# Late queries against early keys as scaled queries times a state, and the expert weight pieces split two steps earlier

## The edit

The block of late queries and early keys is taken out of `exponents`, `scores`, `mix` and `heads`, which now hold two heads' two diagonal blocks in one bank of 512 columns. In its place, once a batch, GpSimd scales the early keys (`weighted_keys`), TensorE multiplies them by the values into a state for each head and spreads the factors of the late queries (`keys_and_factors`), VectorE masks the state and scales the queries (`late_factors`), and one product for each half of the heads adds the result in `heads`. The factors come from two more exponentials and a small store and load ahead of attention, and ScalarE keeps a copy of the late queries while loading. In the shared steps, piece n-3 is split in step n instead of n-5, so in steps 6 to 29 instead of 8 to 31, and VectorE's half of it stands behind the routing work of the step.

```diff
+            def weighted_keys(b, slot):                              # GpSimd
+                wait_from(pool, state_done, b - 1)
+                nc.gpsimd.tensor_tensor(kd[:, slot].unsqueeze(1), v_ext[:, at(TPB * b), :, 0:DH],
+                                        ea[:, at(NH * b, NH)].unsqueeze(1).unsqueeze(3).broadcast_to([P, 1, NH, DH]),
+                                        ALU.mult).then_inc(kd_ready, 1)
...
             def finish(b, u, i):
+                if within(b, -1, B):
+                    weighted_keys(b + 1, 1 - u)
                 if within(b, 2, B):
                     scale(b - 2, u)
                     residual(b - 2, u)
...
-                nc.scalar.activation(decay[:, q], ps[:, 2 * q:2 * q + 2, 0:3 * P], ACT.Exp).then_inc(decay_ready, 1)
+                nc.scalar.activation(decay[:, q], ps[:, q], ACT.Exp).then_inc(decay_ready, 1)
...
-                if not isinstance(n, int) or n >= 8:
-                    piece_high(n - 5, 1 - p, i - 3 + p)
+                if not isinstance(n, int) or 6 <= n < PIECES + 3:
+                    piece_high(n - 3, 1 - p, i - 2 + p)
...
-                nc.vector.scalar_tensor_tensor(cmat[:, pair, j], ps[:, 4 + j, 0:3 * P], QK_SCALE, decay[:, q, j],
+                nc.vector.scalar_tensor_tensor(cmat[:, pair], ps[:, 4 + pair % 2], QK_SCALE, decay[:, pair % 2],
                                                ALU.mult, ALU.mult).then_inc(c_ready, 1)
+            def late_factors(b):                                     # VectorE, behind the mix of pair 2
+                dve.wait_ge(state_done, b + 1)
+                nc.vector.tensor_tensor(st[:], ps[:, 2, 0:C * HPC * VW].rearrange("p (c n) -> p c n", c=C),
+                                        own[:].unsqueeze(1).broadcast_to([P, C, HPC * VW]), ALU.mult)
+                nc.vector.tensor_tensor(qd[:].rearrange("p c q -> p (c q)").unsqueeze(1), q_late[:, at(q_tile(b))],
+                                        ps[:, 3, 0:C * P].unsqueeze(1), ALU.mult).then_inc(late_ready, 1)
...
                 for j in range(2):                                   # exponents
                     h = 2 * pair + j
-                    nc.tensor.matmul(bank[:, 0:S], a_rows[:, u, h, 0:P], m_rows[:, u, h, :], ...)
-                    nc.tensor.matmul(bank[:, S:S + P], a_rows[:, u, h, P:S], m_rows[:, u, h, P:S], ...)
-                    for k in (0, 2):
-                        last = nc.tensor.matmul(bank[:, P * k:P * (k + 1)], ident_b[:], causal[:], ...)
+                    for t in range(TPB):
+                        nc.tensor.matmul(ps[:, q, S * j + P * t:S * j + P * (t + 1)], a_rows[:, u, h, P * t:P * (t + 1)],
+                                         m_rows[:, u, h, P * t:P * (t + 1)], ...)
+                nc.tensor.matmul(ps[:, q], ident_b[:], causal[:].rearrange("p k s -> p (k s)"), ...)
...
                 for j in range(2):                                   # scores
                     h = 2 * pair + j
-                    nc.tensor.matmul(ps[:, 4 + j, 0:S], ks[:, u, h, 0:P], qs[:, u, h, :], start=True, stop=True)
-                    nc.tensor.matmul(ps[:, 4 + j, S:S + P], ks[:, u, h, P:S], qs[:, u, h, P:S], ...)
+                    for t in range(TPB):
+                        last = nc.tensor.matmul(ps[:, 4 + pair % 2, S * j + P * t:S * j + P * (t + 1)],
+                                                ks[:, u, h, P * t:P * (t + 1)], qs[:, u, h, P * t:P * (t + 1)], ...)
...
+            def keys_and_factors(b, u, turn):                        # TensorE, behind the scores of pair 2
+                pe.wait_ge(kd_ready, b + 1)
+                for c in range(C):
+                    nc.tensor.matmul(ps[:, 2, HPC * VW * c:HPC * VW * (c + 1)],
+                                     kd[:, u, HPC * c:HPC * (c + 1)].rearrange("p h d -> p (h d)"),
+                                     v_flat[:, at(NH * VW * TPB * b + HPC * VW * c, HPC * VW)], start=True, stop=True)
+                pe.wait_ge(f_in[u], 16 * (turn + 1))
+                nc.tensor.matmul(ps[:, 3, 0:C * P], spread[:], f_rows[:, u].rearrange("p c q -> p (c q)"), start=True,
+                                 stop=True).then_inc(state_done, 1)
...
                 for j in range(2):                                   # heads
                     h = 2 * pair + j
-                    for t, blocks in ((0, ((0, 0),)), (1, ((1, 0), (2, 1)))):
-                        for k, (block, kt) in enumerate(blocks):
-                            last = nc.tensor.matmul(bank[:, t, h % (NH // 2), :], cmat[:, pair, j, ...], v_flat[...], ...)
+                    for t in range(TPB):
+                        last = nc.tensor.matmul(bank[:, t, h % (NH // 2), :], cmat[:, pair, ...], v_flat[...], ...)
+                if pair % 2 == 1:
+                    pe.wait_ge(late_ready, b + 1)
+                    last = nc.tensor.matmul(bank[:, 1, :, 0:VW], qd[:, side],
+                                            st[:, side].rearrange("p (h e) -> p h e", h=HPC), start=False, stop=True,
+                                            skip_group_check=True)
```

More of the change, by code:

```diff
@@ L137, in flamingo_block @@
         am = nc.dram_tensor("gate_parts", [3, 2, BH, S], BF16, kind="Internal").ap()
+        fd = nc.dram_tensor("late_parts", [BH, 3, P], BF16, kind="Internal").ap()
         ident = sb("ident", [P, P], F32)
@@ L169, in flamingo_block @@
             ident_b = sb("ident_b", [P, P], BF16, early)
-            causal = sb("causal", [P, P], BF16, early)
+            causal = sb("causal", [P, 4, P], BF16, early)
+            spread = sb("spread", [3 * HPC, P], BF16, early)
+            own = sb("own", [P, HPC * VW], F32, early)
+            ea = sb("ea", [P, BH], F32, early)
+            f_rows = sb("f_rows", [3 * HPC, 2, C, P], BF16, early)
             bias = sb("bias", [P, 2, NH], F32, early)
@@ L190, in flamingo_block, with q_tile @@
                 g_tok = sb("g_tok", [P, TPB, 2, BH], F32, loading)
-                am32 = sb("am32", [P, 2, S], F32, loading)
-                am_r = sb("am_r", [P, 2, S], F32, loading)
                 am_p = sb("am_p", [P, 3, 2, S], BF16, loading)
             ones, zf, zt, lf, cs, nd, en_h = (xr_w[:, k, 0:S].bitcast(F32) for k in range(7))
-            decay = sb("decay", [P, 2, 2, 3 * P], F32, early)
-            cmat = sb("cmat", [P, NH // 2, 2, 3 * P], F32, early)
+            am32, am_r = (xr_w[:, k:k + 3:2, 0:S].bitcast(F32) for k in (16, 20))
+            ea_h, f_h = (xr_w[:, 7, P * k:P * (k + 1)].bitcast(F32) for k in range(2))
+            f_p = xr_w[:, 24, 0:3 * P // 2].bitcast(BF16).rearrange("p (a q) -> p a q", a=3)
+            f_r = xr_w[:, 26, 0:P].bitcast(F32)
+            q_late = xr_w[:, :, 0:C * P].bitcast(F32)
+            def q_tile(b):
+                return 8 + 2 * b if isinstance(b, int) and b < 4 else 2 * b + 1
+            decay = sb("decay", [P, 2, 4 * P], F32, early)
+            cmat = sb("cmat", [P, NH // 2, 4 * P], F32, early)
+            kd = sb("kd", [P, 2, NH, DH], F32, early)
+            st = sb("st", [P, C, HPC * VW], F32, early)
+            qd = sb("qd", [P, C, P], F32, early)
             den = sb("den", [P, 2, 2, TPB, NH // 2], F32, early)
@@ L213, in flamingo_block @@
         w16 = sb("w16", [P, PIECES, 2, PIECE], F16)
-        xt = sb("xt", [P, 4, 2 * C, P], F16)
-        slot_xt = sb("slot_xt", [P, 4, 2 * C, P], F16)
+        y = sb("y", [P, 2, D], F32)
         slot_i = sb("slot_i", [P, TOP, TT], U32)
@@ L219, in flamingo_block @@
         adds_before = sb("adds_before", [P, NT], I32)
+        slot_meta = sb("slot_meta", [P, 4, ROW // 2 - D], U32)
+        xt = sb("xt", [P, 4, 2 * C, P], F16)
+        slot_xt = sb("slot_xt", [P, 4, 2 * C, P], F16)
         act_g = sb("act_g", [P, HID], F32)
@@ L278, in flamingo_block @@
         am_ready, am_out = sem("am_ready"), sem("am_out")
+        marks_ready, f_ready, f_split, f_out = (sem(n) for n in ("marks_ready", "f_ready", "f_split", "f_out"))
+        f_in = [sem(f"f_in{u}") for u in range(2)]
+        kd_ready, state_done, late_ready = sem("kd_ready"), sem("state_done"), sem("late_ready")
         dve_step, x_stats_done, division, residual_added = (
@@ L349, in load_gates, with load_factors @@
                 sp.dma_start(a_rows[3:6, u], am[:, 1, at(NH * b, NH), :]).then_inc(heads_in[u], 16)
+            def load_factors(b, u):
+                sp.dma_start(f_rows[:, u], fd.rearrange("n a q -> (n a) q")[at(3 * NH * b, 3 * NH)].rearrange(
+                    "(c r) q -> r c q", c=C)).then_inc(f_in[u], 16)
             def load_heads(b, u, i):
-                sp.wait_ge(s_ready, NH * (b - 1))
+                sp.wait_ge(s_ready, NH // 2 * (b - 1))
                 load_qk(b, u)
                 load_gates(b, u)
+                load_factors(b, u)
             for b in range(2):
@@ L362, in _ @@
                 load_gates(b, b)
+            sp.wait_ge(f_split, 1)
+            sp.dma_start(fd, f_p).then_inc(f_out, 16)
+            sp.wait_ge(f_out, 16)
```

(115 more changed lines are left out.)

2 lines of the change are left out of this document (removed).

## What the kernel has to compute

```python
# per batch and head; q from layernorm(x), k = v = ctx
cs = cumsum(log_sigmoid(fg))
log_D[s, t] = cs[s] - cs[t] + ig[t]            # for t <= s, else -inf
D = exp(log_D - log_D.max(-1))
C = (q @ k.T) / sqrt(32) * D
h = (C / (max(abs(C.sum(-1)), exp(-max_log_D)) + eps)) @ v
x = x + tanh(g) * layernorm(h) * ln_scale
# then, on xn = layernorm(x):
w = softmax over the top 2 of (xn @ gate_w), zero elsewhere
ffn = sum_e w[e] * swiglu(xn, ew1[e], ew2[e], ew3[e]) + swiglu(xn, sw1, sw2, sw3)
x = x + tanh(g2) * ffn
```

## Where the time went without the edit

| | before |
|---|---|
| time, median of 3 runs | 671.28 us |
| the profiled execution: its time, its span | 674.23 us, 672.5 us |
| TensorE (PE) busy, weight loads (PEld) busy | 600.4 us (89%), 459.8 us |
| VectorE (DVE), ScalarE (ACT), GpSimd (POOL) busy | 380.0 us, 311.9 us, 299.5 us |
| 160 to 190 us: PE, DVE, ACT, POOL busy of 30 us | 30.00, 23.42, 18.57, 20.79 us |
| 260 to 280 us: PE, DVE, ACT, POOL busy of 20 us | 18.15, 15.81, 9.26, 4.84 us |
| granted clock 160 to 190 us, and 370 to 400 us (1.00 is full) | 1.00, 0.89 |

### Profiler output for the unedited kernel

One profiled execution on the slowest core, in us unless ns is written; L12 is line 12 of the kernel. 1 busy time (PEld: TensorE's weight loads), 2 busy tenths in 40 slices (PEclk: granted clock), 3 DMA queues, 4 the chain that ended last, 5 costly groups with the idle time before them and its releaser, 6 DMA issues.

```text
span 672.5 us, 17589 instructions
## 1 busy us (share of the span) xinstructions
PE 600.4 (89%) x5110; PEld 459.8 (68%) x5111; DVE 380.0 (57%) x876; ACT 311.9 (46%) x508; POOL 299.5 (45%) x349
## 2 busy tenths in 40 slices
PE   0585599999999988989999799999999999999991
PEld 0574498999999867778887365566556556556551
DVE  5877569877777767877767333333333333333330
ACT  0466245666656543355555244444444444444440
POOL 8400014666676740578775034344334334334432
PEclk9977599999999689999999799999999999999996
DMA  7898657997677132599999488888888888888872
GB/s 225 258 330 251 169 164 202 221 217 189 179 203 188 32 79 48 148 272 283 298 302 290 74 142 144 134 138 136 137 137 136 137 132 141 135 135 139 138 112 39
DMA packets 249330, 114.87 MB, mean 171 GB/s; under 512 B 165056, under 2 KB 242496, under 8 KB 249296
## 3 DMA queue, kind: packets, MB, share of 16 engines
q1 hardware_dynamic: 197424, 74.89, 50.7%
q0 software_dynamic: 13344, 18.36, 16.2%
q10 hardware_dynamic: 38528, 21.18, 10.8%
HBM read 36.30 MB, written 41.77 MB: 116 GB/s over the span
## 4 chain that ended last, share of the span: by engine, by line
PE 73%; DVE 9%; DMA 8%; issue 3%; ACT 3%; POOL 1%; DVEq 0%; POOLq 0%; SPq 0%; ACTq 0%
PE ps L1391 25%; PE ps L1399 12%; PE ps L1303 12%; PE ps L1367 9%; PE ps L1379 5%; DMA out_dram<-y,slot_meta 4%; PE ps L1286 2%; PE ps L1277 2%; PE ps L1272 2%; PE ps L1236 2%; DMA xs<-in_x_dram 1%; DMA qk_split<-split 1%; DVE hid L1124 1%; DVE cmat L906 1%; PE ps L1274 1%
## 5 line engine op out<-in xcount | busy, mean ns | idle before, releaser
L1391 PE MATMUL ps<-w,slot_xt 128*128 x852 | 197.7, 382 | 4.7 <-DVE w L964 4.7
L597 POOL DMA_INDIRECT out_dram<-y,slot_meta x71 | 110.0, 1549 | 193.4 <-DMA out_dram<-y,slot_meta 145.2
L1391 PEld LDWEIGHTS ps<-w,slot_xt 128*128 128x128 f16 x852 | 83.9, 98 | 91.8 <-issue 7.6
L1124 DVE TENSOR_TENSOR hid<-act_g,ps 128x512 f32<-128x512 f32 x103 | 70.7, 687 | 131.8 <-PE ps L1391 130.0
L1399 PE MATMUL ps<-w,stage 128*128 x852 | 105.9, 275 | 3.5 <-DMA stage<-stage 3.5
L1399 PEld LDWEIGHTS ps<-w,stage 128*128 128x128 f16 x852 | 83.7, 98 | 29.1 <-issue 4.5
L1303 PE MATMUL ps<-v_ext,cmat 128*128 128x46 f32 (+1 forms) x768 | 98.0, 290 | 0.4 <-DVE hbuf L933 0.4
L769 ACT ACTIVATE stage<-hid 128x512 f16<-128x512 f32 x71 | 44.7, 630 | 107.5 <-DVE hid L1124 107.5
L1303 PEld LDWEIGHTS ps<-v_ext,cmat 128*128 128x128 f32 x768 | 92.9, 196 | 0.5 <-issue 0.4
L1367 PE MATMUL ps<-xt,shared_pieces 128*128 128x256 f16 x768 | 92.0, 278 | 0.0
L582 POOL DMA_INDIRECT slots<-xr,slot_i x64 | 70.7, 1104 | 46.8 <-DVE xr L1065 27.6
(11 more groups left out here) (184 smaller groups left out, 736.8 us busy)
## 6 DMA issues: line engine op xcount, KB each, us to landing
stage<-in_L_ffn_ew_dram SPq DMA_DIRECT2D x22, 512.0 KB, 4.7
slots<-pad_row ACTq DMA_DIRECT2D x15, 680.0 KB, 3.7
qk_split<-split ACTq DMA_DIRECT2D x16, 512.0 KB, 4.4
qs<-qk_split SPq DMA_DIRECT2D x48, 128.0 KB
ks<-qk_split SPq DMA_DIRECT2D x48, 128.0 KB
xs<-in_x_dram SPq DMA_DIRECT2D x16, 256.0 KB, 3.8
c_raw<-in_ctx_dram SPq DMA_DIRECT2D x16, 256.0 KB, 5.5
out_dram<-y SPq DMA_DIRECT2D x16, 256.0 KB, 3.5
```

What stands on the lines that cost most here:

```text
L597: nc.gpsimd.indirect_dma_start(out=out, out_offset=bass.IndirectOffsetOnAxis(ap=slot_meta[:, u, E:E + 1], axis=0), in_=y[:, u % 2], in_off ...
L1124: nc.vector.tensor_tensor(hid[:], act_g[:], ps[:, 2 + p], ALU.mult).then_inc(hid_ready, 1)
L1391: last = nc.tensor.matmul(ps[:, 2 * m + p], x_t[:, D * a + P * c:D * a + P * (c + 1)], w, start=k == 0, stop=k == len(terms) - 1)
```

## On the chip

Slower: a run takes 3.8% more time than it did.

The change made the kernel slower: 699.45 us median of 4 runs (691.77 to 716.29) against 670.91 us (669.24 to 673.16) for the kernel before, a ratio of 1.0385 with a 95% interval of 1.029 to 1.048. The forecast was 655 us. Single runs of the changed kernel and of some variants lie far apart, because they differ in how long TensorE's clock is low (mean granted clock 0.904 in the run of 691.77 us, 0.868 in that of 716.29 us), and this befalls the kernel before too: of its 39 runs beside the variants 35 took 669.63 to 675.55 us, at a clock of 0.954 to 0.966, and four, of which there is no trace, took 736.51 to 739.07 us, at 0.868 to 0.874.

A forecast was written before the change was run, and what follows sets the result against it. TensorE sets attention's pace, but GpSimd would then hold a batch at about 8.3 us: attention gives 14 to 16 us, earlier pieces 3 to 5 less about 2, a small store and load cost up to 1; likeliest 655 us, range 645 to 664.

The forecast's parts named there:

- TensorE alone would save 1.2 to 1.7 us a batch: Attention: 2.7 us a batch taken away, 1.0 to 1.55 us of new instructions added; 19 to 27 us saved in all.
- GpSimd, with 0.65 us more in a fixed order, would hold a batch at about 8.3 us: Attention: GpSimd gains 256 elements a batch, about 0.65 us, against only 1.1 us of waiting for h_mv each.
- So attention gives 14 to 16 us: Attention as a whole: with GpSimd holding the batch, it gives 14 to 16 us rather than 25.
- The slower case of the prediction: Attention: GpSimd's added work and ScalarE and VectorE handovers stall each batch, say 0.5 us, giving 680 us; slower had chance 0.07.
- The pieces would give 3 to 5 us at the end of the shared steps, less 2 us: Last shared step to experts: gap and slow first product shrink 3 to 5 us; splits at 256 to 289 us eat about 2.

## Review

### Why the prediction was wrong

The main cause of the measured outcome is TensorE's clock. The changed attention runs ahead of what feeds it, twice stands still (1.60 us for the load of the gate rows at 115 us, 2.07 us for transposed rows at 184 us), and behind each gap the granted clock falls from full to half (2.4 to 1.2 GHz) and stays there, with TensorE busy: 88.7 us of the profiled execution. A batch takes 7.35 to 7.83 us at full clock where it doesn't wait and 14.3 to 14.7 us at half, so this costs about 44 us, an estimate as half of 88.7. The last heads of attention start 23 us later than before (247.51 against 224.17 us), so the shorter batches saved some 20 us of the 44.

- *TensorE alone would save 1.2 to 1.7 us a batch.* Right at full clock: with its logits and without a wait a batch takes 7.83 us against about 9.2 us, 1.4 us saved.
- *GpSimd, with 0.65 us more in a fixed order, would hold a batch at about 8.3 us.* Right in mechanism, but only where TensorE is fed: with the loads of queries and keys and ten batches' transposes left out, a batch takes mostly 8.4 us, the chain of waits runs along GpSimd's order, the added product takes 0.61 us, and the kernel, whose routing changes with the transposes left out, takes 655.8 us. That the size came out is in part luck: 9.2 us less the 1.1 us of waiting and with the 0.65 us added is 8.75 us, not 8.3, and by that sum attention would have been forecast to give 7 us.
- *So attention gives 14 to 16 us.* This is the step that failed: attention lost about 23 us. It priced engines by their busy time, and a wait by its own length. It left out SyncE's queue, whose loads and transposes took 12.1 us from release to landing, where TensorE now leaves them 9.6 us and before left them 11.5 us (and one batch's took 8.2 us then); and it took the full clock as given. The slower case of the prediction had stalls of 0.5 us a batch from GpSimd's work and from handovers, 680 us: stalls came, but two over 1 us, both from loads and transposes, and their price was the clock.
- What shows that a gap, and not the new products, takes the clock down: the kernel before, with its own products and one gap of 3.57 us made by holding up SyncE once, ran at half clock for 163.8 us from that gap on and took 749.7 us (746.98 to 751.35), against 672.3 us.
- What shows that running ahead makes the gaps: with two needless products for each pair of heads, about 27 us of added work, the changed kernel had no gap over 0.6 us in attention from 77 us on, kept the full clock there, and took 672.9 us instead of 699.5 us.
- *The pieces would give 3 to 5 us at the end of the shared steps, less 2 us.* Right in mechanism: the first expert product fell from 5.00 to 2.76 us. Alone on the kernel before, this part gave a ratio of 0.9974 (0.9955 to 0.9993), 2 us by the medians. What the prediction didn't see is that the slow 5.00 us were half clock too, from 371.1 to 377.9 us, behind 4.71 us of idle time.

The Trainium skill, "TensorE: Matmul & The Clock Gate", section "HAM oscillation — how this bites in real kernels", tells of products that wait for DMA and find the clock gated when they go on. The trace agrees in that the fall at 185.3 us stands behind a DMA wait of 2.07 us, though it came 0.5 us after the products had gone on. The same page, section "Part 1: The HAM clock gate (the "warmup" mystery)", says that for modelling, the ramp penalty, the cost of products that run before the clock is up, is under 1% of a typical kernel's span. As a price for these stretches it would be far too low: by the estimate above they cost 44 of 690 us, 6%, and the one gap put into the kernel before cost 77 of 672 us, 11%.

### What to carry to other kernels

Before TensorE is made faster, look at what each of its feeders (load, transpose, other engine) has left in time from release to use; taking 1.4 us from a batch takes it from them too. A gap on TensorE is not priced by its length, which in these runs didn't tell how long the clock would stay low, nor by itself whether it would fall: look at the granted clock behind it, and beware a busy row of 100%, which looks the same at half speed. If the feeders can't be hurried at once, a faster stage may have to wait for them in step, and then it gains nothing, as here with needless products added (672.9 against 672.5 us).

### What the runs showed of the hardware

Gaps of TensorE in attention from 80 us on, and the half clock behind them, from the profiled executions (smaller gaps, none with a fall behind it, are left out):

| kernel | gap, us, and where | half clock behind it |
|---|---|---|
| changed | 0.77 at 100.5; 0.97 at 166.9 | none |
| changed | 1.60 at 115.1 | 117.1 to 154.6, 37.5 us |
| changed | 2.07 at 184.8 | 185.3 to 236.5, 51.2 us |
| before, SyncE held up once | 3.57 at 147.1 | 144.9 to 308.7, 163.8 us |
| before | 0.35 at 224.2, ahead of the last heads | 224.3 to 234.6, 10.2 us |
| before, pieces split two steps earlier | 0.35 at 225.4, ahead of the last heads | 227.5 to 230.9, 3.4 us |
| changed, a part of the loads issued by ScalarE | 0.96 at 87.3 | 88.6 to 92.0, 3.4 us |
| the same | 1.41 at 105.3 | 105.7 to 228.6, 122.9 us |
| changed, loads of queries and keys left out | 2.68 at 126.0 | 127.5 to 206.0, 78.5 us |
| the same | 1.70 at 235.2 | 236.7 to 253.8, 17.1 us |
| changed, those loads and ten batches' transposes left out | 1.49 at 123.5 | 126.1 to 129.5, 3.4 us |
| the same | 0.80 at 207.3, ahead of the last heads | 208.0 to 214.8, 6.8 us |
| changed, two needless products a pair added | none over 0.6 | none |

In these stretches of attention the clock fell in every gap over 1 us or within 3 us of its end, and most falls lasted far longer than the gap, under back-to-back products. Length alone doesn't settle it, though. The clock also fell behind gaps of 0.35 (twice), 0.80 and 0.96 us, in three of these four cases around the last heads, narrow products. In the changed kernel's shared steps, where the products have 256 columns, and ahead of its first expert product gaps of 1.29 to 2.43 us between 279 and 395 us left it at full. So what TensorE runs around a gap may count as well; no run tried that by itself. What ends such a stretch isn't settled either: the length doesn't follow the gap's, 3.4 to 163.8 us behind gaps of 1.41 to 3.57 us, and at 154.6 and 236.5 us TensorE ran the same products as in the batches before. That the wider products of the kernel with the needless ones help to hold the clock, beside the missing gaps, wasn't tried by itself.
